# A decoder layer with a routed mixture on one core: five routing groups of 1, 2, 2, 2 and 1 tiles in place of four pairs

## The chip, the cores and the metric

The kernel runs on one core of a Trainium2 chip. The metric is the device time of one execution in microseconds. TensorE is PE, VectorE DVE, ScalarE ACT, GpSimd POOL and SyncE SP; each runs its own in-order queue of instructions, and they meet through semaphores.

## The reference, cut to what matters

The input `x` has 4 x 1024 tokens of width 256, the context 4 x 77 rows. Four residual parts follow each other:

```python
x = x + jnp.tanh(g_xattn[0]) * film(layernorm(x), ctx)        # tanh over (token, text row, channel), softmax, scale and shift
x = x + jnp.tanh(g_ffn[0]) * lora_linear(layernorm(x))
x = x + jnp.tanh(g_xattn[1]) * cross_attention(layernorm(x), ctx)   # 16 heads
x = x + jnp.tanh(g_ffn[1]) * mixture(layernorm(x))
```

where the mixture is

```python
topk_idx, tw = _route(x, router_w, bias)      # 4 of 16 experts, chosen within 2 of 4 expert groups
combine = (jax.nn.one_hot(topk_idx, E, dtype=tw.dtype) * tw[..., None]).sum(1)
h = jnp.einsum('td,edf->etf', x, gate_w)
u = jnp.einsum('td,edf->etf', x, up_w)
y = jnp.einsum('etf,efd->etd', jax.nn.silu(h) * u, down_w)
routed = jnp.einsum('etd,te->td', y, combine)
sh = jax.nn.silu(x @ sh_gate_w) * (x @ sh_up_w) @ sh_down_w
```

## The kernel before

**Steps and slots.** The 4096 tokens are 8 tiles of 512 tokens, each of NT = 4 chunks of 128. Work is laid out by hand in steps of 54 slots; the builder loops over steps (numbered from 0) and slots, and each engine's queue gets what is due in that slot, in that order. In step s the scan of tile s runs (77 x 2 tanh passes over 128 x 512 on ACT, L1251, and products with them on PE, L1020), and at the same time the front of tile s - 1: softmax and FILM at slots 1 to 6, the linear part, attention (scores at slots 31 to 41, their low halves on POOL, L852), the last norm at slot 45, routing scores at the end. Steps 8 and later have no scan, steps 9 and later no front.

**Choosing and placing.** In slot 4 of step s + 2, `choose` (L1531 on) picks each token's four experts for tile s. For a group of tiles, `place` (L1549 to L1582 on DVE) then counts tokens per expert, gives every (token, expert) pair a slot in blocks of 128 rows that belong to one expert each, writes the blocks' owners to `ids` and the slots to `slot_i`. POOL then scatters the rows of the group to `xs_rows` in HBM by indirect DMAs (L823), one per chunk and choice: 32 for two tiles, from slot 6 on, four in every third slot up to step 7 and two per slot after. The groups are four pairs of tiles, placed in steps 3, 5, 7 and 9 (the fourth, sixth, eighth and tenth). A group has 2 x 16 blocks of rows and E = 16 spare ones, 48 in all.

**Units.** A unit is 256 rows (two blocks) of a group, or one half of a shared expert for a tile. `plan` puts one in every third slot where a group has units left. PE makes gate and up products, ACT applies SILU (L1278), DVE multiplies (PROD, L1656, once for each unit), ACT rounds to the high half (L1270), POOL or, from step 8 on, DVE (L1650) makes the low half, PE the down product; its rows go to `y_rows` in HBM. Ahead of a unit SP loads its rows transposed (L674, six slots ahead; the first of a group waits for all of the group's scatters) and the two down matrices (L693). There are 4 x 24 routed and 32 shared units, 128 in all.

**Adding the rows.** After a group's units are stored, POOL gathers the four rows of each token, chunk by chunk: four indirect DMAs for each (L776). DVE adds them with their weights to a chunk of x (L1601). `COMB_AT` gives the first slot and the spacing of chunks for groups 0, 1 and 2; group 0 gathers into one buffer (`xscan`), the others into a ring of six. The chunk comes from `x_part` in HBM by two `xc` buffers, and goes out from them. The last group's eight chunks come after the last step: POOL waits for all stored rows, gathers, DVE adds straight into `x`, SP stores.

**Pace.** POOL keeps in step through `keep_pace`, a wait for the scan's products up to step 7 and for the units' up products after it.

## Time and profile before

| what | value |
|---|---|
| three runs | 1533.99, 1540.49, 1541.37 us, median 1540.49 |
| profiled execution | 1539.94 us, its span 1538.2 us |
| PE, DVE, ACT, POOL busy | 83%, 62%, 70%, 34% of the span |
| units | 128 |
| mean granted clock of PE | 0.937 |

The span runs from the first to the last instruction. Start times below are microseconds from its beginning. A share of DMA is the mean busy share of the core's 16 DMA engines; packets of one engine can overlap, so it can go over 1.

### The profile page before, as it was taken

How to read it: one execution, taken by the hardware profiler on the slowest of the kernel's cores; microseconds unless marked ns; L12 is line 12 of the kernel's file. 1: busy time of each engine (PE TensorE's matmuls, PEld its weight loads, DVE VectorE, ACT ScalarE, POOL GpSimd, SP SyncE). 2: the span in 40 equal slices, each digit the busy share in tenths (PEclk: the TensorE clock that was granted, in tenths of full speed). 3: DMA queues.
4: the chain of work that ended last, by engine and by line, in shares of the span. 5: the costliest groups of instructions: out<-in, count | busy, mean ns of one | idle time of the engine just before them, and what ended most of it. 6: DMA issues, size and time to landing. Idle time of an engine off the chain costs nothing.

```text
span 1538.2 us, 34591 instructions
## 1 busy us (share of the span) xinstructions
PE 1275.3 (83%) x11876; PEld 754.6 (49%) x11876; DVE 951.2 (62%) x2301; ACT 1080.4 (70%) x1781; POOL 527.8 (34%) x505
## 2 busy tenths in 40 slices
PE   5776776888588989998999899989997996979860
PEld 2212242334134555665465546555566675667750
DVE  7997648644853576468646785697448867323423
ACT  4998887786796989888988897887993352323320
POOL 1101022121273321324642545247435342704316
PEclk8878998988889999999999999999999999999985
DMA  7763702313131443355533564444447545679953
GB/s 210 228 198 90 170 1 69 106 37 88 35 110 42 118 123 105 73 148 153 174 93 108 160 175 116 126 115 141 111 122 199 172 118 139 211 184 256 285 170 119
DMA packets 234433, 207.59 MB, mean 135 GB/s; under 512 B 121945, under 2 KB 191137, under 8 KB 234273
## 3 DMA queue, kind: packets, MB, share of 16 engines
q1 hardware_dynamic: 210017, 160.29, 38.5%
q0 software_dynamic: 12288, 33.57, 7.1%
q10 hardware_dynamic: 11968, 11.54, 2.2%
q8 instruction: 108, 1.77, 0.5%
q14 instruction: 52, 0.43, 0.1%
HBM read 110.01 MB, written 70.16 MB: 117 GB/s over the span
## 4 chain that ended last, share of the span: by engine, by line
PE 47%; DVE 21%; ACT 20%; issue 6%; POOL 4%; DMA 2%; SPq 0%; POOLq 0%; DVEq 0%; ACTq 0%
ACT tanh_tiles L1251 17%; PE psF L1020 8%; PE psE L866 6%; PE psE L868 5%; PE psE L867 5%; PE psY L866 3%; PE psY L868 2%; PE psY L867 2%; PE psF L866 2%; PE psF L872 2%; POOL work L852 2%; PE psF L867 1%; PE psF L868 1%; PE psF L1190 1%; DVE xc L1601 1%
## 5 line engine op out<-in xcount | busy, mean ns | idle before, releaser
L1251 ACT ACTIVATE tanh_tiles<-feat,text_bias 128x512 f32<-128x512 f32 x1232 | 774.3, 713 | 65.4 <-DVE feat L1627 57.8
L1020 PE MATMUL psF<-tanh_tiles,wslide 128*32 128x512 f32 x2464 | 364.4, 652 | 61.1 <-ACT tanh_tiles L1251 60.5
L1270 ACT CAST hid<-tile 128x512 f16<-128x512 f32 x128 | 78.5, 614 | 135.5 <-DVE tile L1656 122.8
L799 POOL TENSOR_TENSOR hid<-tile,hid 128x512 f16<-128x512 f32 x76 | 88.5, 1165 | 229.4 <-ACT hid L1270 228.9
L1656 DVE TENSOR_TENSOR tile<-tile,psE 128x512 f32<-128x512 f32 x128 | 87.4, 683 | 127.4 <-PE psE L868 72.3
L866 PE MATMUL psY<-down,hid 128*128 128x256 f16 x512 | 141.5, 276 | 27.9 <-issue 12.4
L823 POOL DMA_INDIRECT xs_rows<-xs,slot_i x128 | 126.1, 985 | 99.3 <-issue 35.6
L852 POOL TENSOR_TENSOR work<-work 128x512 f16<-128x512 f32 (+1 forms) x80 | 95.6, 1198 | 156.2 <-DVE work L1797 156.2
L866 PE MATMUL psE<-xg,up_hi 128*128 128x128 f16 x768 | 146.2, 219 | 1.5 <-ACT tile L1278 1.3
L866 PE MATMUL psE<-xg,gate_hi 128*128 128x128 f16 x768 | 141.8, 220 | 6.4 <-issue 5.3
L1020 PEld LDWEIGHTS psF<-tanh_tiles,wslide 128*32 128x32 f32 x2464 | 53.4, 111 | 190.8 <-ACT tanh_tiles L1251 145.1
L867 PE MATMUL psE<-xg,up_hi 128*128 128x128 f16 x768 | 146.2, 219 | 0.0
L868 PE MATMUL psE<-xg,up_lo 128*128 128x128 f16 x768 | 145.9, 219 | 0.0
L868 PE MATMUL psE<-xg,gate_lo 128*128 128x128 f16 x768 | 141.9, 220 | 0.0
L867 PE MATMUL psE<-xg,gate_hi 128*128 128x128 f16 x768 | 141.9, 220 | 0.0
L868 PE MATMUL psY<-down,hid 128*128 128x256 f16 x512 | 140.9, 275 | 0.0
L867 PE MATMUL psY<-down,hid 128*128 128x256 f16 x512 | 140.8, 275 | 0.0
L1278 ACT ACTIVATE tile<-psE 128x512 f32<-128x512 f32 x128 | 75.6, 591 | 83.4 <-PE psE L868 81.2
L1797 DVE CAST work<-work 128x512 f16<-128x512 f32 (+1 forms) x80 | 55.1, 689 | 100.8 <-ACT work L1321 100.4
L1321 ACT ACTIVATE work<-psF 128x512 f32<-128x512 f32 (+1 forms) x80 | 47.0, 596 | 65.2 <-PE psF L1181 54.3
L866 PEld LDWEIGHTS psY<-down,hid 128*128 128x128 f16 x512 | 50.1, 98 | 86.7 <-issue 64.0
L776 POOL DMA_INDIRECT tanh_tiles<-y_rows,slot_i x64 | 62.1, 970 | 76.3 <-PE psE L868 58.9
(311 smaller groups left out, 2867.0 us busy)
## 6 DMA issues: line engine op xcount, KB each, us to landing
down<-down_split SPq DMA_DIRECT2D x208, 256.0 KB
y_rows<-hid SPq DMA_DIRECT2D x52, 256.0 KB, 2.5
xs_rows<-peakT SPq DMA_DIRECT2D x24, 512.0 KB, 6.3
y_rows<-tanh_tiles ACTq DMA_DIRECT2D x44, 256.0 KB, 2.6
down_split<-hid SPq DMA_DIRECT2D x18, 256.0 KB, 3.1
xscan<-in_x SPq DMA_DIRECT2D x8, 512.0 KB, 5.7
x<-in_x SPq DMA_DIRECT2D x8, 512.0 KB, 4.8
w_lin<-w_split SPq DMA_DIRECT2D x15, 256.0 KB, 2.9
```

What stands on the lines that cost most here:

```text
L776: pool.indirect_dma_start(dst[:, k], None, y_dram[g], bass.IndirectOffsetOnAxis(ap=slot_i[:, g % 3, c, k:k + 1], axis=0)).then_inc(rows_go ...
L799: pool.tensor_tensor(hid_lo[:, n], tile[:, v.n % 2], hid_hi[:, n], ALU.subtract).then_inc(glo_done, 1)
L823: pool.indirect_dma_start(xs_dram[g % 2], bass.IndirectOffsetOnAxis(ap=slot_i[:, g % 3, c, k:k + 1], axis=0), xs[:, c // NT, c % NT], None ...
L852: pool.tensor_tensor(p_lo[0:rows, k], p32[0:rows, m % 2], p_hi[0:rows, k], ALU.subtract).then_inc(p_lo_ready, 1)
L866: pe.matmul(out_, lh, rh, start=n == 0, stop=False)
L867: pe.matmul(out_, lh, rl, start=False, stop=False)
L868: last = pe.matmul(out_, ll, rh, start=False, stop=n == len(terms) - 1)
L1020: last = pe.matmul(psF[32 * j:32 * j + 32, RHO, :], wslide[:, c, 31 - g:63 - g], tanh_tiles[:, st.at(SETS, 2 * g + c) % HRING, j], start=g ...
L1251: act.activation(tanh_tiles[:, n % HRING, j], feat[:, c], ACT.Tanh, bias=text_bias[:, c, col:col + 1]).then_inc(h_ready, 1)
L1270: act.copy(hid_hi[:, n], tile[:, v.n % 2]).then_inc(ghi_done, 1)
L1278: act.activation(tile[:, v.n % 2], psE[:, 2 * v.n % 3], ACT.Silu).then_inc(silu_done, 1)
L1656: dve.tensor_tensor(tile[:, n], tile[:, n], psE[:, (2 * v.n + 1) % 3], ALU.mult).then_inc(g_done, 1)
```

## The change

The eight tiles are divided into five groups of 1, 2, 2, 2 and 1 tiles. They are placed in steps 2, 4, 6, 8 and 9 (the third, fifth, seventh, ninth and tenth). A group of one tile has 16 + 16 = 32 blocks, 16 units; a group of two 48 blocks, 24 units. `plan` takes units of the first group that has some left, from slot 36 of the step that places it on, and there is one step more (LAST). Two regions of `xs_rows` are used in turn, `ids` has three places in its ring, and a place in it is written again when the group three before has been read. Placing, scattering and gathering work on the columns of the group's own tiles. The four chunks of group 0 are added from slot 0 of step 6, those of group 1 as before in step 8, group 2's from slot 16 of step 9 on and group 3's from slot 27 of step 10 on, every four slots; the chunks of tiles 6 and 7 are added in `x` itself; the last group has four chunks.

```diff
-GROUPS = STEPS // 2
+TILES = [(0,), (1, 2), (3, 4), (5, 6), (7,)]
+GROUPS = len(TILES)
+PLACED = {ts[-1] + 2: g for g, ts in enumerate(TILES)}
 CHUNKS = 2 * NT
-BLOCKS = 48
-NPAIR = BLOCKS // 2
-ROWS_G = BLOCKS * P
-WORDS = NPAIR
+BLOCKS_OF = [len(ts) * TOK * TOPK // P + E for ts in TILES]
+PAIRS_OF = [n // 2 for n in BLOCKS_OF]
+FIRST_R = [sum(PAIRS_OF[:g]) for g in range(GROUPS)]
+REGION = [0, 1, 0, 1, 0]
+BLOCKS = max(BLOCKS_OF)
+REGION_ROWS = [P * max(n for n, at in zip(BLOCKS_OF, REGION) if at == r) for r in range(max(REGION) + 1)]
+PIECE = 512
+FILL_AT = (1, 2)
+WORDS = BLOCKS // 2
+IN_XSCAN = len(TILES[0]) * NT
+KEPT = STEPS - 2
 PLACE = 4
-LAST = STEPS + 2
+LAST = STEPS + 3
-PIECES = 12
-COMB_AT = [(6 * SLOTS, 5), (8 * SLOTS, 5), (10 * SLOTS, 5)]
+COMB_AT = [(6 * SLOTS, 5), (8 * SLOTS, 5), (9 * SLOTS + 16, 4), (10 * SLOTS + 27, 4)]
+def chunks(g):
+
+    return [t * NT + j for t in TILES[g] for j in range(NT)]
+
+
+def columns(g):
+
+    return (0, CHUNKS) if len(TILES[g]) == 2 else (TILES[g][0] % 2 * NT, (TILES[g][0] % 2 + 1) * NT)
+
+
+def last_unit(g):
+
+    return OF_R[FIRST_R[g] + PAIRS_OF[g] - 1]
...
-            if 6 <= u < 10 and s < LAST:
+            if 6 <= u < 10 and s - 2 < STEPS:
                 continue
-            behind, now = (s - 5) // 2, (s - 3) // 2
-            g = now if s % 2 == 0 or u >= 12 else behind
-            if 0 <= g < GROUPS and nxt[g] < NPAIR and s >= 2 * g + 3:
-                routed(s, u, g)
+            left = [g for g in range(GROUPS) if nxt[g] < PAIRS_OF[g] and (s, u) >= (TILES[g][-1] + 2, 12)]
+            if left:
+                routed(s, u, left[0])
...
-            g = (s - 3) // 2
-            return g if i == PLACE and s % 2 and 0 <= g < GROUPS else None
+            return PLACED.get(s) if i == PLACE else None
...
-                    sp.wait_ge(added, CHUNKS)
+                    sp.wait_ge(added, IN_XSCAN)
...
+            def store_chunk(n):
+
+                sp.wait_ge(added, n + 1)
+                t, j = n // NT, n % NT
+                if t < KEPT:
+                    sp.dma_start(ov[t][:, j], xc[:, n % 2]).then_inc(xc_stored[n % 2], 16)
+                else:
+                    sp.dma_start(ov[t][:, j], x[:, t % 2, j]).then_inc(final_stored, 16)
 
...
-                g = (s - 3) // 2
-                if s % 2 and 0 <= g < GROUPS and i >= SCATTER:
+                g = PLACED.get(s)
+                if g is not None and i >= SCATTER:
+                    lo, hi = columns(g)
                     if i == SCATTER:
-                        pool.wait_ge(xs_done, 2 * g + 2)
+                        pool.wait_ge(xs_done, TILES[g][-1] + 1)
                         pool.wait_ge(slots_ready, g + 1)
-                        if g < 2:
-                            pool.wait_ge(zero_filled, 16 * PIECES * (g + 1))
+                        held = [h for h in range(g) if REGION[h] == REGION[g]]
+                        if not held:
+                            pool.wait_ge(zero_filled[REGION[g]], 16 * REGION_ROWS[REGION[g]] // PIECE)
                         else:
-                            for v in [OF_R[(g - 1) * NPAIR - 1 - m] for m in range(XGRING)]:
+                            for v in [OF_R[last_unit(held[-1]).r - m] for m in range(XGRING)]:
                                 pool.wait_ge(xg_loaded[v.r % XGRING], 16 * (v.r // XGRING + 1))
-                    mine = [n for n in range(CHUNKS * TOPK) if scatter_slot(n, s) == i]
+                    mine = [n for n in range((hi - lo) * TOPK) if scatter_slot(n, s) == i]
                     if mine:
                         keep_pace(i, s)
                     for n in mine:
-                        c, k = n // TOPK, n % TOPK
-                        pool.indirect_dma_start(xs_dram[g % 2], bass.IndirectOffsetOnAxis(ap=slot_i[:, g % 3, c, k:k + 1], axis=0),
+                        c, k = lo + n // TOPK, n % TOPK
+                        pool.indirect_dma_start(xs_dram[REGION[g]], bass.IndirectOffsetOnAxis(ap=slot_i[:, g % 3, c, k:k + 1], axis=0),
...
             for m, count in enumerate(group_stored(GROUPS - 1)):
                 pool.wait_ge(y_stored[m], count)
-            for c in range(CHUNKS):
-                gather((GROUPS - 1) * CHUNKS + c)
+            for n in chunks(GROUPS - 1):
+                gather(n, GROUPS - 1)
...
 
-                n = g % 2
-                cols = CHUNKS * E
+                lo, hi = columns(g)
+                cols, blocks = (hi - lo) * E, BLOCKS_OF[g]
+                mine, wide = slice(lo, hi), hi - lo
                 dve.wait_ge(pos_ps, g + 1)
-                dve.wait_ge(xs_done, 2 * g + 2)
...
                 if g >= 3:
-                    dve.wait_ge(added, CHUNKS * (g - 2))
-                two = owner.rearrange("p (w b) -> p w b", b=2)
-                dve.scalar_tensor_tensor(out=ids[0:1, n], in0=two[:, :, 1], scalar=float(E), in1=two[:, :, 0],
+                    gone = last_unit(g - 3)
+                    dve.wait_ge(up_ps, gone.n + 1)
+                    for m in gone.entries:
+                        dve.wait_ge(down_loaded[m % 4], 16 * (m // 4 + 1))
+                    dve.wait_ge(added, chunks(g - 3)[-1] + 1)
+                two = owner[:, 0:blocks].rearrange("p (w b) -> p w b", b=2)
+                dve.scalar_tensor_tensor(out=ids[0:1, g % 3, 0:blocks // 2], in0=two[:, :, 1], scalar=float(E), in1=two[:, :, 0],
                                          op0=ALU.mult, op1=ALU.add).then_inc(ids_ready, 1)
...
+            def add_chunk(g, n):
+
+                t, j = n // NT, n % NT
+                if t < KEPT:
+                    dve.wait_ge(xc_loaded[n % 2], 16 * (n // 2 + 1))
+                    dst = xc[:, n % 2]
+                else:
+                    dve.wait_ge(y_used, OF_S[t, EX - 1, 1].y_used[1])
+                    dst = x[:, t % 2, j]
+                if g:
+                    dve.wait_ge(rows_got[buffer(n)], 16 * (gathers_before(n) + TOPK))
+                else:
+                    dve.wait_ge(gathered, 16 * TOPK * (n + 1))
+                add_rows(dst, rows_ring[buffer(n)] if g else xscan, g, n % CHUNKS).then_inc(added, 1)
```

## Rows read from the trace of the kernel before

**Rows 1.** The page, part 4: engines on the chain that ended last.
```profile
PE 47%; DVE 21%; ACT 20%; issue 6%; POOL 4%; DMA 2%; SPq 0%; POOLq 0%; DVEq 0%; ACTq 0%
```

**Rows 2.** Steps 2 to 10, tail: window, busy PE, PEld, DVE, ACT, POOL, PEclk, DMA, GB/s.
```profile
247.80:397.00 149.20, 116.98 (x779) 51.03 (x778) 84.84 (x227) 114.71 (x191) 30.07 (x27) 0.87 0.29 77
397.00:544.20 147.20, 118.45 (x971) 58.63 (x970) 85.96 (x229) 122.58 (x202) 60.32 (x54) 0.92 0.28 82
544.20:694.70 150.50, 144.23 (x1446) 86.80 (x1445) 89.82 (x224) 134.62 (x221) 37.72 (x30) 1.00 0.42 115
694.70:847.20 152.50, 145.02 (x1463) 87.26 (x1462) 99.11 (x247) 134.72 (x221) 68.82 (x62) 1.00 0.47 133
847.20:1002.00 154.80, 144.98 (x1446) 86.65 (x1444) 109.43 (x256) 134.87 (x221) 69.20 (x62) 1.00 0.51 144
1002.00:1161.00 159.00, 150.56 (x1507) 91.48 (x1505) 104.25 (x244) 134.21 (x219) 75.54 (x71) 0.99 0.41 120
1161.00:1280.60 119.60, 101.31 (x1085) 79.80 (x1083) 98.14 (x220) 46.22 (x74) 52.37 (x46) 0.97 0.62 170
1287.70:1391.20 103.50, 83.91 (x930) 68.73 (x931) 37.47 (x72) 27.39 (x48) 39.93 (x38) 0.93 0.66 187
1391.20:1483.50 92.30, 83.50 (x1022) 71.36 (x1021) 37.74 (x66) 28.65 (x51) 27.82 (x28) 1.00 0.99 252
1483.50:1538.20 54.70, 4.08 (x36) 3.16 (x34) 16.88 (x34) 2.38 (x4) 30.27 (x32) 0.57 0.41 125
```

**Rows 3.** The chain that ended last, step 9 and the end: start, us, what.
```profile
1345.44 2.43 DMA xs_rows<-xs,slot_i
...
1531.14 2.77 DMA feat<-y_rows,slot_i
```

**Rows 4.** Timeline of the tail, POOL's first two gathers: start, us, instruction [idle before].
```profile
1492.38 0.94 POOL L776 DMA_INDIRECT xscan<-y_rows,slot_i  x1 [41.83 <-DMA y_rows<-tanh_tiles]
1493.63 0.95 POOL L776 DMA_INDIRECT xscan<-y_rows,slot_i  x1 [0.30 <-issue]
```

**Rows 5.** Timeline of step 9 on DVE: the choice, and placing's first and last instruction.
```profile
1292.18 1.22 DVE L1531 TENSOR_REDUCE grank<-work 128x64 f32<-128x1024 f16 x1 [3.84 <-POOL work L794]
...
1295.22 0.17 DVE L1549 TENSOR_SCALAR work<-psF 128x16 f32<-128x16 f32 x1
...
1302.20 0.68 DVE L1582 TENSOR_REDUCE wk<-xn 128x32 f32<-128x512 f32 x1
```

**Rows 6.** Timeline of step 6 on POOL: the second chunk's first gather.
```profile
865.50 0.96 POOL L776 DMA_INDIRECT xscan<-y_rows,slot_i  x1 [4.15 <-DVE xc L1601]
```

**Rows 7.** Timeline of step 8: first and last of 28 gathers, choice, fifth addition, low half.
```profile
1169.03 1.10 POOL L776 DMA_INDIRECT tanh_tiles<-y_rows,slot_i  x1 [0.15 <-issue]
...
1172.54 1.21 DVE L1531 TENSOR_REDUCE grank<-work 128x64 f32<-128x1024 f16 x1
...
1221.97 0.94 POOL L776 DMA_INDIRECT tanh_tiles<-y_rows,slot_i  x1 [0.31 <-issue]
...
1225.50 2.04 DVE L1601 SCALAR_TENSOR_TENSOR xc<-xscan,wk,xc 128x256 f32<-128x256 f32 x4
...
1232.47 1.15 POOL L852 TENSOR_TENSOR work<-work 128x512 f16<-128x512 f32 x1 [9.55 <-DVE work L1797]
```

**Rows 8.** Timeline of step 9 on POOL: the first and the 28th scatter.
```profile
1303.09 1.45 POOL L823 DMA_INDIRECT xs_rows<-xs,slot_i  x1 [10.94 <-DVE slot_i L1581]
...
1338.40 0.96 POOL L823 DMA_INDIRECT xs_rows<-xs,slot_i  x1 [0.30 <-issue]
```

**Rows 9.** Timeline of step 9 on DVE: PROD of group 2's last, group 3's first unit.
```profile
1344.20 0.69 DVE L1656 TENSOR_TENSOR tile<-tile,psE 128x512 f32<-128x512 f32 x1 [2.84 <-PE psE L868]
...
1359.26 0.69 DVE L1656 TENSOR_TENSOR tile<-tile,psE 128x512 f32<-128x512 f32 x1 [1.40 <-PE psE L868]
```

**Rows 10.** Windows of the last steps, without and with gathers; columns as in rows 2.
```profile
1360.00:1391.00 31.00, 28.57 (x354) 24.65 (x354) 7.60 (x11) 10.13 (x18) 3.83 (x4) 1.00 0.81 210
...
1420.00:1440.00 20.00, 18.37 (x234) 15.90 (x232) 8.38 (x16) 6.05 (x11) 10.35 (x11) 1.00 1.21 288
```

138 lines of the change are left out of this document (62 added, 76 removed).

## The prediction

> **What bounds the kernel now.** I read the page first: the chain that ended last is divided between PE, DVE and ACT [rows 1], so no single engine explains the whole time. Next I read the table by step [rows 2], cut where `feat` is copied for the next tile (steps 2 to 7), and where the first unit of steps 9 and 10 begins. It shows three regimes.
>
> Steps 2 to 7 last 147 to 159 us each with ACT busy 83 to 89% of them (77% in step 2): the scan's tanh paces them, and units of the mixture lie mostly beside it. Step 8 has no tanh. It lasts 119.6 us, PE is busy 101.3 of it and DVE 98.1: the front of tile 7, an in-order chain through DVE, PE, ACT and POOL, has little slack. Steps 9 and 10 are units alone, 36 of them in 195.8 us. Then come 54.7 us with almost nothing on PE.
>
> The chain of waits says what holds the end [rows 3]: in step 9 the last scatter of group 3 lands, only then can the loads for its first unit go; at the end a gather of rows is what the last additions wait for. The timeline of that tail [rows 4] shows POOL issuing a gather every 1.25 us, 32 of them, 4 per chunk.
>
> **What a unit and a placing cost inside the tanh steps.** Steps 3 and 5 both place a group and have 8 and 16 units: 152.5 - 147.2 = 5.3 us for 8 units, 0.66 each. Steps 4 and 5 both have 16 units, only step 5 places: 152.5 - 150.5 = 2.0 us. Placing keeps DVE for 7.7 us from its first instruction to the last (1295.22 to 1302.88) [rows 5], so here about a quarter of a delay of DVE comes through (2.0 / 7.7 = 0.26); tanh covers the rest. Step 6 has 16 units, no placing and group 0's eight chunks: 154.8 - 150.5 = 4.3 us for these.
>
> **Steps 2 to 7 under the change.** The new order of units, worked out from the rules of the plan, has 8, 16, 8, 16, 16, 16 units in steps 2 to 7 (before 4, 8, 16, 16, 16, 16), 16 in step 8, and 18, 18 and 4 in steps 9, 10 and 11 (before 18 and 18). That is 136 units instead of 128, since every group has E = 16 spare blocks and there is one group more.
> - Step 2: four units and a placing, 2.6 + 2.0 = +4.6 us. The scatters share POOL with the key and value stage; step 7 of before has that mixture and no more than 159.0 us, so I add nothing for it.
> - Step 3: eight more units, no placing: +3.3. Step 4: the reverse, -3.3. Steps 5 and 7 lose a placing: -2.0 each.
> - Step 6: a placing +2.0, half of the chunks -2.2, and a new collision. Group 0's gathers use one buffer, each waits for the addition before it (4.15 us in the row) [rows 6], and here they stand in POOL's queue among 32 scatters. By the issue spacings I find two additions late by some 5 to 6 us, 11 us of DVE time, at 0.26: +2.9. Sum of the step +2.7.
>
> Together +3.3 us. Bounds: -2 if the units of step 2 and the collision are free, +11 if the collision's 11 us come through in full.
>
> **Step 8: the new collision.** Before, POOL has only group 1's gathers there [rows 7]: 28 stand ahead of the first low half of the scores (L852), and are issued from 1169.0 to 1222.9; L852 starts at 1232.5 when DVE is ready for it. The change puts group 3's placing and 32 scatters ahead of L852 too, two per slot in slots 6 to 21. The placing itself comes on DVE ahead of the FILM stage of tile 7, with no tanh as cover: +7 (the slots are there when the reduction of 1302.20 begins, 7.0 us after placing began). The choice begins at 1172.5, placing 3.0 us after a choice, so slots are ready at about 1172.5 + 3.0 + 7.0 = 1182.5 [rows 5, 7]. From there POOL must issue 32 scatters at 1.31 us (28 of them took from 1303.09 to 1338.40 in step 9 [rows 8]) and the 20 gathers that are left ahead of L852 at 1.25: 42 + 25 = 67 us, to about 1250. That is 17.5 us behind the 1232.5 of now. The fifth chunk's addition, at slot 29, waits as well: its gathers are issued by about 1237 and land some 4 us later, while the addition stood at 1225.5. Behind L852 on POOL stand the later gathers and low halves; behind the addition on DVE the casts of the scores; PE's P·V product waits for L852, and all of step 9's beginning for the end of that front. PE has 18 us idle in the step, of which it gains a little by running ahead, so I take +15. Bounds: 0 if the front's own waits swallow it, +22 if DVE's stall and POOL's add up.
>
> The Trainium skill, in "SBUF — State Buffer", section on the "DVE blocks DMA" trap, says that a DMA issued from GpSimd is starved of descriptors while a DVE instruction holds the shared port pair, which would stretch these scatters further. The rows do not show it: the last gather of the 28, issued in a step in which DVE is busy 0.82 of the time, took 0.94 us like those in the quiet tail [rows 2, 4, 7]; it comes back as a rival.
>
> **Steps 9 to 11.** Placing a group of one tile in step 9 has half of the columns: about -1.7 us. Now the gain: in step 9 the first unit of group 3 begins 15.1 us after the one before it (1344.20 to 1359.26) [rows 9], where others follow at 5.4; it waits for the last scatter, which lands at 1347.9 [rows 3]. With group 3 placed in step 8 its first units are long scattered, and group 4's first unit comes only in step 10: -9.7. Against it stand four more units, at 92.3 / 17 = 5.4 us, the pace of step 10: +21.5.
>
> Group 2's and group 3's chunks are added there at a spacing of four slots in place of five. POOL has room (5 us of gathers in some 7.2), DVE too. DMA engines are nearly full in that stretch: share 0.81 with units alone, 1.21 with gathers [rows 10], with units at about the same pace, and step 10's unit pace is PE's own. Of the shared `xc` buffers, two for 24 chunks, SP will wait a little longer. I take +2 (0 to +9, below). Sum of the steps: -1.7 - 9.7 + 21.5 + 2 = +12.1.
>
> The Trainium skill's "DMA: Bandwidth & Descriptors", section "Where 436 GB/s comes from", puts HBM's limit for one core at about 358 GB/s; the 288 GB/s of the row would then leave a quarter free and the +2 would be 0. The share of 1.21 in the row is why I keep the 2.
>
> **Tail.** The last group has 4 chunks, not 8: 16 gathers fewer at 1.25 us (1492.38 to 1493.63) [rows 4] = -20.1. What remains is the same: last unit, its store, landing, four gathers, additions, one output. Group 3's gathers (to slot 1 of step 11) are done long before the last unit is stored in slot 20.
>
> **Sum.** +3.3 + 15 + 12.1 - 20.1 = +10.3 us on the profiled execution's own 1539.94 gives 1550.2. That execution is 0.55 us under the median of three, so I predict 1551 us. Its own range is 1544 to 1558. Of this kernel 0.5% is 7.7 us, about what a measurement can tell from no change.
>
> **Rivals.**
> 1. Not slower: step 8 swallows the placing and the scatters. One mechanism, the slack of tile 7's front: the sum without the 15 is -4.7, 1536 us. For it: PE idles 18 us and POOL 67 us of that step, and tanh steps let only a quarter through. Against it: no tanh is left there, and POOL's sequence is fixed ahead of L852. It decides when less than 5 us of the 15 comes through. Chance 0.27.
> 2. Faster: besides that, the early units are free and late units run closer to PE's own pace, so that the -20 and the -9.7 remain against little more than the four units: about 1529. Chance 0.09.
> 3. DMA engines bind under the denser gathers: 25% more gather traffic on the 0.40 that gathers add to the share makes 1.31 of 1.21, 8% on some 20 units of 5.4 us, +9 in place of +2: 1558. For it, shares over 1; against it, units at 5.4 with and without gathers. Chance 0.10.
> 4. The port rule above: scatters stretched to the longest seen, 1.45 against 0.96 [rows 8], 32 x 0.5 = 16 us more in step 8: 1567. Only that one instruction speaks for it. Chance 0.04.
>
> Forecast 0.50. Of it about 0.1 falls within 0.5%, with most of the first rival. So slower by over 0.5% 0.54, within 0.30, faster by over 0.5% 0.16. The range of 8 in 10 is 1533 to 1563: it holds the forecast, the first rival and the third, and cuts the ends.
>
> **What would show it.** In the changed profile: eight PROD multiplications in step 2, 136 in all; steps 2 and 3 longer by some 8 us together, 4, 5 and 7 shorter by 2 to 3; step 8 at about 135 us, its first L852 after an idle POOL of zero, since the queue is late; no gap of 15 us in the units of step 9 apart from the one at the choosing and placing; four units after step 10; 16 gathers at the end, 35 us from the last PROD to the end in place of 54.7. The prediction fails if step 8 stays near 120 us (then 1536), if late units take clearly more or less than 5.4 us, or if a wait of SP for `xc` or of POOL for group 3's stored rows pushes the last units.

## The result, and the profile after

The changed kernel takes 1575.96 us (median of 8 runs, 1572.62 to 1579.98) against 1538.59 for the kernel before (8 runs, 1533.99 to 1542.56): 1.0244 of it, with a 95% interval of 1.0224 to 1.0263. It is slower, as forecast, but by 37 us and not by 10, and outside the predicted range. Its profiled execution took 1577.68 us with a span of 1575.5.

The chain that ended last, by engine (page, part 4, against [rows 1]):

```profile
PE 47%; ACT 19%; DVE 17%; POOL 6%; issue 6%; DMA 4%; SPq 1%; POOLq 0%; DVEq 0%; ACTq 0%
```

PE's share is what it was. DVE and ACT gave up 5 points between them; POOL and DMA took 4. That points at queues and transfers, and the windows and runs below say which.

The windows by step answer to [rows 2], with the same columns: steps 1 to 7, step 8, steps 9 to 11, tail. Steps 8 and 9 begin here at the choice (the TENSOR_REDUCE into `grank`), which is the same instruction in every kernel, and the window of steps 9 to 11 ends at the last PROD. Between step 7 and step 8 lie 11.5 us that are nearly the same in all.

```profile
120.10:252.00 131.90, 97.99 (x685) 40.43 (x684) 81.08 (x221) 102.11 (x169) 21.18 (x21) 0.88 0.30 73
252.00:408.90 156.90, 127.23 (x1017) 61.09 (x1016) 95.77 (x256) 122.82 (x202) 51.26 (x47) 0.91 0.42 116
408.90:559.50 150.60, 144.58 (x1446) 86.99 (x1445) 89.79 (x225) 134.63 (x221) 37.72 (x30) 1.00 0.37 102
559.50:704.70 145.20, 120.69 (x982) 57.96 (x981) 85.69 (x231) 123.77 (x203) 60.38 (x54) 0.92 0.33 94
704.70:855.20 150.50, 144.35 (x1446) 86.76 (x1445) 89.81 (x224) 134.62 (x221) 37.71 (x30) 1.00 0.39 106
855.20:1024.10 168.90, 149.31 (x1462) 88.56 (x1461) 106.08 (x263) 135.39 (x221) 85.06 (x78) 0.95 0.48 138
1024.10:1177.00 152.90, 148.70 (x1490) 90.95 (x1489) 94.48 (x222) 133.66 (x219) 44.06 (x39) 1.00 0.35 98
1188.50:1328.20 139.70, 109.92 (x1128) 85.47 (x1128) 101.33 (x247) 44.52 (x74) 84.23 (x76) 0.90 0.63 171
1328.20:1540.40 212.20, 183.54 (x2134) 153.55 (x2135) 91.98 (x176) 61.40 (x109) 80.09 (x80) 0.98 0.94 234
1540.50:1575.50 35.00, 4.15 (x35) 3.02 (x33) 9.05 (x18) 2.38 (x4) 15.17 (x16) 0.60 0.39 124
```

The kernel before, at the same two late cuts:

```profile
1172.50:1292.20 119.70, 101.82 (x1102) 79.76 (x1100) 93.97 (x225) 44.47 (x74) 49.52 (x44) 0.99 0.59 164
1292.20:1483.50 191.30, 163.58 (x1902) 136.76 (x1903) 74.56 (x136) 54.82 (x97) 63.51 (x64) 0.96 0.82 219
```

Three windows hold most of the loss: step 6 (168.9 against 154.8), step 8 (139.7 against 119.7) and steps 9 to 11 (212.2 against 191.3). In step 6 ACT is busy for the same 135 us as before, so the 14 us are idle time of the engine that paces the step. In step 8 ACT is busy for the same 44.5 us, and POOL goes from 49.5 to 84.2 us. DVE and PE are busy there for 7 and 8 us more: DVE has the placing, and PE's mean granted clock fell from 0.99 to 0.90.

Step 6, timeline of the two late additions of group 0 and the last gathers ahead of each, columns as in [rows 4]:

```profile
900.15 0.94 POOL L801 DMA_INDIRECT xscan<-y_rows,slot_i  x1 [0.30 <-issue]
...
904.52 2.04 DVE L1630 SCALAR_TENSOR_TENSOR xc<-xscan,wk,xc 128x256 f32<-128x256 f32 x4 [2.23 <-DMA xscan<-y_rows,slot_i]
...
917.96 0.94 POOL L801 DMA_INDIRECT xscan<-y_rows,slot_i  x1 [0.30 <-issue]
...
921.99 2.05 DVE L1630 SCALAR_TENSOR_TENSOR xc<-xscan,wk,xc 128x256 f32<-128x256 f32 x4 [6.81 <-DMA xscan<-y_rows,slot_i]
```

DVE stands still for 2.23 and 6.81 us, 9.0 together. These gathers stand in POOL's queue among the scatters of the step; comb0_late below tests whether that is the reason.

Step 8, timeline: the choice, the slots' cast, first and last scatter, the last gather ahead of the low half of the scores, the low half itself. They answer to [rows 7].

```profile
1188.51 1.21 DVE L1560 TENSOR_REDUCE grank<-work 128x64 f32<-128x1024 f16 x1
...
1198.42 0.18 DVE L1610 CAST slot_i<-work 128x32 int32<-128x32 f32 x1
...
1199.40 1.40 POOL L850 DMA_INDIRECT xs_rows<-xs,slot_i  x1 [3.92 <-issue]
...
1256.93 0.99 POOL L850 DMA_INDIRECT xs_rows<-xs,slot_i  x1 [0.30 <-issue]
...
1268.27 0.94 POOL L801 DMA_INDIRECT tanh_tiles<-y_rows,slot_i  x1 [0.30 <-issue]
1269.23 2.27 POOL L879 TENSOR_TENSOR work<-work 128x512 f16<-128x512 f32 x2
```

The low half, which waited 9.55 us for DVE before, now starts in the instant in which the last gather leaves POOL. It stands 1269.23 - 1188.51 = 80.7 us behind the choice; before it was 1232.47 - 1172.54 = 59.9. That is 20.8 us later, and the step is 20.1 longer. From the low half to the next choice it takes 59.7 us before and 59.0 after. So all of the loss lies ahead of the low half. The granted clock fell there too, from 0.97 to 0.85, while PE stood idle for longer; behind it it is 1.00 and 0.97, and that stretch is no longer than before. The clock can therefore be left out as a cause of its own.

The tail did what was forecast: 16 gathers, at 1.25 us,

```profile
1549.63 0.94 POOL L801 DMA_INDIRECT tanh_tiles<-y_rows,slot_i  x1 [26.04 <-DMA y_rows<-tanh_tiles]
...
1568.43 0.95 POOL L801 DMA_INDIRECT tanh_tiles<-y_rows,slot_i  x1 [0.30 <-issue]
```

and 35.0 us in place of 54.7. The 15.1 us gap of [rows 9] is gone as well. But further on in step 9 a new one has come, PROD to PROD 13.2 us where others follow at 5.4, and the chain of waits names what fills it, a load of `down` that took 6.82 us to land (3.1 is the page's median):

```profile
1398.40 0.69 DVE L1700 TENSOR_TENSOR tile<-tile,psE 128x512 f32<-128x512 f32 x1 [2.15 <-PE psE L895]
1411.62 0.68 DVE L1700 TENSOR_TENSOR tile<-tile,psE 128x512 f32<-128x512 f32 x1
```

```profile
1404.91 6.82 DMA down<-down_split
```

The load was not only slow to land but also late to leave: SP's queue held it for 3.57 us with the issue of a load of rows, which takes 1.25 at the median of these steps.

```profile
1400.62 3.57 SPq L694 DMA_TRANSPOSE xg<-xs_rows  x1
```

Earlier in step 9 stands a smaller gap, 9.4 us from the seventh to the eighth PROD behind the choice. There the collision of step 6 comes back: group 2's first gathers are due at slot 16, and leave POOL only behind the last of the 16 scatters. DVE waits 6.08 us for them.

```profile
1357.63 0.96 POOL L850 DMA_INDIRECT xs_rows<-xs,slot_i  x1 [0.30 <-issue]
1358.89 0.98 POOL L801 DMA_INDIRECT tanh_tiles<-y_rows,slot_i  x1 [0.30 <-issue]
...
1368.68 2.06 DVE L1630 SCALAR_TENSOR_TENSOR xc<-tanh_tiles,wk,xc 128x256 f32<-128x256 f32 x4 [6.08 <-DMA tanh_tiles<-y_rows,slot_i]
```

Waits from the choice of step 9 on (who waited, for what: us in total, times, longest), after and then before:

```profile
DVE xc L1630 <- DMA xc<-x_part: 24.5, 6, 10.0
SPq L733 <- DMA out_x<-xc: 19.0, 6, 5.9
PE psY L893 <- DMA down<-down_split: 8.8, 9, 2.6
```

```profile
DVE xc L1601 <- DMA xc<-x_part: 14.6, 4, 5.0
SPq L714 <- DMA out_x<-xc: 4.2, 3, 1.7
PE psY L866 <- DMA down<-down_split: 9.4, 2, 8.3
```

PE's wait for `down` is as long in total before, but 8.3 us of it are one wait.

### The profile page after: what moved, and what is told of

Read it like the earlier page. It is cut to its first block, busy times and chain, and to the rows that moved or that the text cites. A ratio compares the mean times of both kernels' runs of the same rounds, so it can differ in the third digit from the quotient of the medians.

```text
span 1575.5 us, 36091 instructions
## 1 busy us (share of the span) xinstructions
PE 1319.9 (84%) x12356; PEld 788.5 (50%) x12356; DVE 956.3 (61%) x2339; ACT 1096.3 (70%) x1805; POOL 538.6 (34%) x509
## 4 chain that ended last, share of the span: by engine, by line
PE 47%; ACT 19%; DVE 17%; POOL 6%; issue 6%; DMA 4%; SPq 1%; POOLq 0%; DVEq 0%; ACTq 0%
ACT tanh_tiles L1280 16%; PE psF L1048 9%; PE psE L893 6%; PE psE L895 5%; PE psE L894 5%; PE psY L893 3%; PE psY L895 2%; PE psY L894 2%; POOL xs_rows L850 2%; PE psF L893 2%; PE psF L899 2%; POOL tanh_tiles L801 2%; DMA down<-down_split 2%; PE psF L895 1%; PE psF L894 1%
## 5 line engine op out<-in xcount | busy, mean ns | idle before, releaser
L1299 ACT CAST hid<-tile 128x512 f16<-128x512 f32 x136 | 83.5, 614 | 168.1 <-DVE tile L1700 166.3
L893 PE MATMUL psY<-down,hid 128*128 128x256 f16 x544 | 150.4, 276 | 32.8 <-issue 11.9
L1700 DVE TENSOR_TENSOR tile<-tile,psE 128x512 f32<-128x512 f32 x136 | 92.8, 683 | 138.7 <-PE psE L895 70.9
L893 PE MATMUL psE<-xg,up_hi 128*128 128x128 f16 x832 | 160.7, 221 | 2.2 <-ACT tile L1307 1.8
L893 PE MATMUL psE<-xg,gate_hi 128*128 128x128 f16 x832 | 155.0, 222 | 7.8 <-issue 7.8
L894 PE MATMUL psE<-xg,up_hi 128*128 128x128 f16 x832 | 160.5, 221 | 0.0
L895 PE MATMUL psE<-xg,up_lo 128*128 128x128 f16 x832 | 160.1, 221 | 0.0
L895 PE MATMUL psE<-xg,gate_lo 128*128 128x128 f16 x832 | 155.3, 222 | 0.0
L894 PE MATMUL psE<-xg,gate_hi 128*128 128x128 f16 x832 | 155.2, 222 | 0.0
L895 PE MATMUL psY<-down,hid 128*128 128x256 f16 x544 | 149.8, 275 | 0.0
L894 PE MATMUL psY<-down,hid 128*128 128x256 f16 x544 | 149.7, 275 | 0.0
L1048 PEld LDWEIGHTS psF<-tanh_tiles,wslide 128*32 128x32 f32 x2464 | 54.2, 112 | 172.5 <-ACT tanh_tiles L1280 125.0
L1307 ACT ACTIVATE tile<-psE 128x512 f32<-128x512 f32 x136 | 80.4, 591 | 83.3 <-PE psE L895 79.5
L1836 DVE CAST work<-work 128x512 f16<-128x512 f32 (+1 forms) x80 | 54.2, 677 | 111.0 <-ACT work L1350 110.6
L801 POOL DMA_INDIRECT tanh_tiles<-y_rows,slot_i x80 | 81.1, 1013 | 54.3 <-DMA y_rows<-tanh_tiles 26.0
L893 PEld LDWEIGHTS psE<-xg,up_hi 128*128 x832 | 82.1, 99 | 28.5 <-issue 20.9
```

The costliest lines, as they stand in the source:

```text
L801: pool.indirect_dma_start(dst[:, k], None, y_dram[g], bass.IndirectOffsetOnAxis(ap=slot_i[:, g % 3, c, k:k + 1], axis=0)).then_inc(rows_go ...
L893: pe.matmul(out_, lh, rh, start=n == 0, stop=False)
L894: pe.matmul(out_, lh, rl, start=False, stop=False)
L895: last = pe.matmul(out_, ll, rh, start=False, stop=n == len(terms) - 1)
L1048: last = pe.matmul(psF[32 * j:32 * j + 32, RHO, :], wslide[:, c, 31 - g:63 - g], tanh_tiles[:, st.at(SETS, 2 * g + c) % HRING, j], start=g ...
L1299: act.copy(hid_hi[:, n], tile[:, v.n % 2]).then_inc(ghi_done, 1)
```

## The experiments

Lengths of the steps in each profiled execution, us, cut as above. Steps 1 and 2 are added up, since the same code divides them as 128.3 + 160.1 in one kernel and 132.3 + 157.3 in another.

```
                       1+2    3     4     5     6     7     8   9-11  tail
before               277.6 147.2 150.5 152.4 154.9 158.9 119.6 191.3  54.7
after                288.8 150.6 145.2 150.5 168.9 152.8 139.7 212.2  35.1
comb0_late           289.6 150.6 146.9 150.5 158.3 154.0 140.3 207.5  34.9
gather1of4           289.3 150.6 146.9 150.5 168.1 152.8 127.8 213.8  35.5
spacing5             288.4 150.6 145.2 150.5 168.2 152.8 140.6 206.8  36.8
xc_ring4             287.8 150.6 146.8 150.5 167.9 152.8 140.4 211.3  35.6
before_doses         280.7 155.9 151.3 164.7 154.9 159.0 119.7 192.0  54.8
last_split           276.7 145.6 150.5 152.4 155.0 159.1 125.9 224.2  34.7
after_mended         288.2 150.6 145.2 150.5 157.8 152.9 130.7 205.3  35.2
before_late_adding   276.0 145.6 150.5 152.5 156.4 158.9 122.5 196.7  55.3
before_add_in_9      277.6 147.2 150.5 152.5 155.1 159.0 113.1 197.0  54.9
after_add_in_9       288.1 150.6 144.0 150.5 157.5 152.8 121.4 206.5  35.8
units_of_step2_later 281.2 151.7 147.6 150.5 169.1 152.8 139.1 209.9  35.8
late_gather1of4      289.5 150.4 146.8 150.5 168.1 152.8 140.3 202.1  35.2
```

Each row is one profiled execution. Where kernels have the same code, the rows show how far a length moves by itself: steps 1 and 2 take 276.0 to 280.7 us in the kernels of before's kind, and steps 9 to 11 take 207.5 to 213.8 in after, comb0_late, gather1of4 and units_of_step2_later.

Two tables from the timelines help to read steps 8 and 9. Step 8 falls into two parts, up to the first low half of the scores, which POOL makes, and from there to the next choice, which waits for a ranking on POOL (us):

```
                     choice to low half   low half to choice
before                     59.9                59.7
after                      80.7                59.0
gather1of4                 68.1                59.7
last_split                 66.2                59.7
after_mended               62.5                68.2
before_late_adding         54.2                68.3
before_add_in_9            54.2                58.9
after_add_in_9             62.5                58.9
```

Steps 9 to 11: from the choice to the 12th PROD, from the seventh PROD to the eighth, and mean distance of PRODs from the 12th to the last (us):

```
                     choice to 12th   7th to 8th   mean behind the 12th
before                    67.1            3.9            5.40
after                     60.0            9.4            5.64
comb0_late                60.0            8.2            5.46
gather1of4                58.8            8.4            5.74
xc_ring4                  58.8            8.3            5.65
units_of_step2_later      60.1            8.3            5.55
spacing5                  60.9            9.8            5.40
after_mended              59.5            8.9            5.40
last_split                56.2            3.9            5.42
before_late_adding        69.2            3.9            5.54
late_gather1of4           56.2            5.6            5.40
```

**comb0_late.** Group 0's chunks are moved behind the scatters of step 6.

```diff
-COMB_AT = [(6 * SLOTS, 5), (8 * SLOTS, 5), (9 * SLOTS + 16, 4), (10 * SLOTS + 27, 4)]
+COMB_AT = [(6 * SLOTS + 28, 4), (8 * SLOTS, 5), (9 * SLOTS + 16, 4), (10 * SLOTS + 27, 4)]
```

> The changed kernel with group 0's four chunks gathered from slot 28 of step 6 on, every four slots, after the 32 scatters instead of among them. Theory: step 6 grew from 154.8 to 168.9 us because the gathers stand in POOL's queue among the scatters, and DVE's additions, late for that, delay the front in full. Then step 6 shrinks by 8 to 12 us, to 157 to 161, and the kernel to about 1566. Rival: the 14 us are the placing and the pressure of scatters on the low halves, whatever the gathers do. Then step 6 stays within 3 us of 168.9.

Measured: 1564.7 us, 1.0189 of before (1.0155 to 1.0223). Step 6:

```profile
856.10:1014.40 158.30, 147.08 (x1462) 88.61 (x1460) 107.99 (x262) 134.81 (x221) 85.03 (x78) 0.99 0.51 147
```

Same work, same busy time of POOL, and 10.6 us shorter, within the 8 to 12 expected. The place of the gathers among the scatters is the cause of these 10.6. What is left, 158.3 against 154.9 before, is 3.4 us for the placing and the chunks.

**gather1of4.** Group 1 gathers one of its four rows per token; three rows of each are left out of the loads (the additions still run).

```diff
-                for k in range(TOPK):
+                for k in range(1 if g == 1 else TOPK):
...
```

> The changed kernel with only the first of the four gathers of each chunk of group 1, in step 8; DVE still adds four rows, three of them whatever stands in the buffer, so the output lacks three quarters of group 1's routed part. POOL's queue ahead of the first low half of the scores in step 8 falls from 52 to 37 indirect DMAs after the placing. Theory: POOL's queue holds tile 7's front by 13 to 14 us, the placing by 7; then step 8 (choice to choice) falls from 139.7 to 126 to 128 us. Rival 1: the DMA traffic or the placing and additions on DVE do it, and POOL's queue is beside the point; then it stays above 135. Rival 2: the front has no slack and the gathers of before cost too; then it falls to or below 120.

Measured: 1563.36 us (two runs, 1558.78 and 1567.94), 1.017 (1.0122 to 1.0218). Step 8, and its first low half:

```profile
1189.10:1316.80 127.70, 107.08 (x1128) 85.23 (x1128) 101.46 (x246) 44.48 (x74) 61.14 (x52) 0.92 0.59 159
...
1257.12 1.15 POOL L883 TENSOR_TENSOR work<-work 128x512 f16<-128x512 f32 x1 [6.76 <-DVE work L1840]
```

24 gathers fewer, 11.9 us less. The low half waits for DVE again, as before the change, and comes 8.2 us later than it did there. So POOL's queue is worth 11.9 of the 20.1 us, and the other 8.2 come over DVE, where the placing was put at 7. The two kernels without any gather in step 8 agree: 62.5 us to the low half with a placing and 54.2 without.

**spacing5.** Late chunks at five slots, as before the change.

```diff
+COMB_AT = [(6 * SLOTS, 5), (8 * SLOTS, 5), (9 * SLOTS + 16, 5), (10 * SLOTS + 27, 5)]
```

> The changed kernel with groups 2 and 3 added every five slots instead of four, from the same slots. Theory: the denser chunks cost 8 to 10 us in steps 9 to 11 (from the choice of step 9 to the last PROD 212.3 us, with 21.7 of it for the four units more), through SP's waits for the two chunk buffers and the late down loads behind them; then 212.3 falls to 205 to 208. Rival: only the number of chunks in the units' steps counts, not their spacing; then it stays within 2 us of 212.

Measured: 1571.48 us, 1.0221 (1.0195 to 1.0247). Steps 9 to 11 take 206.8 us, as the theory had it, but after and three kernels with its code from the choice of step 9 on lie between 207.5 and 213.8, and by whole times the kernel can't be told from after or from xc_ring4. The trace says more than the times. DVE's wait for loads of `xc` fell from 24.5 to 10.3 us, and behind the 12th unit the units follow at 5.40 us, as in the kernel before; after_mended, with the same spacing, shows the same 5.40, and the five traces with four slots 5.46 to 5.74. So the spacing is the likely cause of what is lost behind the 12th unit, about 6 us. It is not a proof: before_late_adding, also at five slots, has 5.54. The gap ahead of the eighth unit is untouched, 9.8 us, since the first slot is the same.

**xc_ring4.** Four `xc` buffers in place of two, with their semaphores.

```diff
-        xc = sb("xc", [P, 2, D])
+        xc = sb("xc", [P, 4, D])
...
```

> The changed kernel with four chunk buffers (xc) instead of two, spacing as it is. Theory A: SP waits for a chunk's store before the load two chunks later, and the loads of rows and down matrices stand behind it; with four buffers these waits (19.0 us of SP in steps 9 to 11) go and the 212.3 us from the choice of step 9 to the last PROD fall by 4 to 8. Theory B: the DMA engines themselves are full (share 1.0 and more) and the buffers do not matter; then it stays within 2 us.

Measured: 1571.34 us, 1.0216 (1.0189 to 1.0244), steps 9 to 11 211.3 us. SP's wait for stores of `xc` is gone from the list of waits, yet DVE's for the loads is not:

```profile
DVE xc L1630 <- DMA xc<-x_part: 28.6, 7, 12.3
```

So the buffers are not what holds the additions. The longest of these waits, 12.26 us, is not a slow transfer alone. SP's queue stood for 9.59 us in the issue of one load of rows (1.3 at the median), the load of `xc` left behind it at 1505.59, and DVE had been waiting for 5.5 us by then.

```profile
1494.34 9.59 SPq L694 DMA_TRANSPOSE xg<-xs_rows  x1
...
1505.59 0.42 SPq L733 DMA_DIRECT2D xc<-x_part  x1
...
1512.39 2.04 DVE L1630 SCALAR_TENSOR_TENSOR xc<-tanh_tiles,wk,xc 128x256 f32<-128x256 f32 x4 [12.26 <-DMA xc<-x_part]
```

Why an issue takes that long was not tried.

**before_doses.** The kernel before, with 16, 8 and 24 fills of `xc` put on DVE in steps 3, 4 and 5, to measure how much of a delay comes through.

```diff
+                if i == 13 and s in DOSE:
+                    for _ in range(DOSE[s]):
+                        ad.link(dve.memset(xc[:, :, :], 0.0))
```

> The kernel before with idle work on DVE in slot 13, as the kernel adds a chunk: 16, 8 and 24 clears of the unused chunk buffers in steps 3, 4 and 5, each waiting for the one before it. It asks how much of a delay of DVE comes through in a step with tanh. The prediction took 0.26 of it, from a placing of 7.7 us that lengthens a step by 2.0. Theory now: the slack is an amount, not a share: the first 6 us or so are free, what is over comes through in full, and comes on top of a placing's delay in steps 3 and 5. Then a dose of d us lengthens step 4 by d - 6 or nothing, steps 3 and 5 by nearly d. Rival: a share of a quarter; then step 5 grows by a quarter of its dose.

Two of the fills, and the windows of steps 3 to 5:

```profile
434.46 0.48 DVE L1670 MEMSET xc<- 128x512 f32 x1 [0.17 <-DVE x L1774]
435.12 0.48 DVE L1670 MEMSET xc<- 128x512 f32 x1 [0.17 <-DVE xc L1670]
```

```profile
399.40:555.20 155.80, 120.48 (x971) 59.82 (x970) 93.25 (x245) 122.74 (x202) 60.29 (x54) 0.90 0.26 77
555.20:706.50 151.30, 144.76 (x1447) 86.90 (x1445) 92.36 (x232) 134.59 (x221) 37.92 (x30) 1.00 0.43 114
706.50:871.20 164.70, 147.95 (x1462) 88.45 (x1461) 109.14 (x270) 134.82 (x221) 68.78 (x62) 0.97 0.44 122
```

A fill occupies 0.66 us, so the doses are 10.6, 5.3 and 15.8 us. They cost 8.7, 0.8 and 12.3. A share of a quarter would give 2.7, 1.4 and 4.1. So a share of a quarter is out. What fits is an amount: the first 2 to 5 us vanish (4.5 in step 4, 1.9 and 3.5 in steps 3 and 5, which place a group as well), and the rest comes through. Whether all of the rest does is not shown, since each step had one dose only. (1561.35 us, 1.0142, 1.0102 to 1.0182.)

**last_split.** Only the last pair is divided: groups of 2, 2, 2, 1 and 1 tiles.

```diff
-TILES = [(0,), (1, 2), (3, 4), (5, 6), (7,)]
+TILES = [(0, 1), (2, 3), (4, 5), (6,), (7,)]
-COMB_AT = [(6 * SLOTS, 5), (8 * SLOTS, 5), (9 * SLOTS + 16, 4), (10 * SLOTS + 27, 4)]
+COMB_AT = [(6 * SLOTS, 5), (8 * SLOTS, 5), (10 * SLOTS, 5), (10 * SLOTS + 41, 4)]
```

> The changed kernel with groups of 2, 2, 2, 1 and 1 tiles, placed in steps 3, 5, 7, 8 and 9; groups 0 and 1 are added as in the kernel before, group 2 from slot 0 of step 10 every five slots, group 3's four chunks from slot 41 of step 10 every four. So the last pair alone is split. Worked out from the measured terms: steps 2 to 7 as before (0); step 8 has a placing of one tile and 16 scatters: +6 from the placing and 0 to 4 from POOL; steps 9 to 11 have 44 units in place of 36, +43, less 9 for the wait of group 3's first unit and 2 for the smaller placing; tail -19.7. Sum +19 to +23: 1557 to 1561 us. Rival: the eight units more are cheaper late than 5.4 us each, as there is less to add beside them: below 1552.

Measured: 1558.34 us, 1.0127 (1.0098 to 1.0156). The short tail is there (-20.0), step 8 pays 6.3 for placing one tile (half as many scatters), and steps 9 to 11 grow by 32.9. The time is within the 1557 to 1561 expected. The short tail can be had without the costs of steps 1, 2 and 6, and is still outweighed by the eight units more.

**after_mended.** What had been learned so far, put together: group 0 late, group 1's chunks from slot 42 of step 8, four buffers of `xc`, four of `slot_i` and `wk`, late chunks at five slots.

```diff
+COMB_AT = [(6 * SLOTS + 28, 4), (8 * SLOTS + 42, 2), (9 * SLOTS + 16, 5), (10 * SLOTS + 27, 5)]
...
```

> The changed kernel with four things mended together: group 0's chunks from slot 28 of step 6 every four slots; a ring of four for slots and weights, which lets group 1's chunks go to slots 42 to 56 of step 8, every two, behind the low halves; four chunk buffers; groups 2 and 3 every five slots. Theory: step 6 falls by 10.6 us as measured, step 8 by the 12 of POOL's queue and by up to 8 more, since eight additions leave the front as well (to 119 to 127 us), and steps 9 to 11 rise by 0 to 6 for additions and gathers that now stand there, less up to 5 for spacing and buffers: 1545 to 1556 us. It stays slower than the kernel before, because of eight units more at 5.4 us late or a part of it early against 19.7 at the tail. Rival: with the collisions gone it is as fast as the kernel before or faster, below 1541.

Measured: 1552.23 us, 1.0085 (1.0057 to 1.0114). Step 8 gives back 9 us and not the 13 to 20 expected. The low half does come 18.2 us earlier (62.5 us behind the choice and not 80.7), but from there to the next choice it takes 68.2 us in place of 59.0: the gathers that were moved now stand ahead of the next product on POOL. The next run shows it.

**before_late_adding.** The same move of group 1's chunks, and the four `xc` buffers, in the kernel before.

```diff
-COMB_AT = [(6 * SLOTS, 5), (8 * SLOTS, 5), (10 * SLOTS, 5)]
+COMB_AT = [(6 * SLOTS, 5), (8 * SLOTS + 42, 2), (10 * SLOTS, 5)]
...
```

> The kernel before with four chunk buffers, and group 1's eight chunks added from slot 42 of step 8 on every two slots, behind tile 7's scores, in place of slots 0 to 35. Theory: in step 8 the front of tile 7 has no slack, so eight additions of 2 us and their waits that leave it shorten step 8 by 8 to 16 us; in step 9 the last gathers stand ahead of group 3's scatters on POOL and cost up to 6 of it: 1525 to 1535 us. Rival: step 8 is bound by PE (101 us busy of 119.6) and what leaves DVE gives nothing: 1537 or more, if the scatters come later too.

Measured: 1545.76 us over 12 runs, 1.0036 (1.0017 to 1.0054). The expectation failed: step 8 is 2.9 us longer, not shorter. POOL shows why:

```profile
1241.02 1.16 POOL L852 TENSOR_TENSOR work<-work 128x512 f16<-128x512 f32 x1 [8.41 <-DVE work L1797]
...
1287.63 0.95 POOL L776 DMA_INDIRECT feat<-y_rows,slot_i  x1 [0.30 <-issue]
1288.59 2.13 POOL L793 TENSOR_TENSOR work<-work,lower 128x1024 f16<-128x1024 f16 x1
```

The low half again waits for DVE only. It comes 5.7 us earlier than before. But L793, the ranking that the choice of step 9 waits for, starts as the last of a dense row of gathers leaves, and from the low half to the choice it takes 68.3 us in place of 59.7. The queue was moved from one product to the next.

**before_add_in_9.** Group 1's chunks wholly into step 9, in the kernel before.

```diff
-COMB_AT = [(6 * SLOTS, 5), (8 * SLOTS, 5), (10 * SLOTS, 5)]
+COMB_AT = [(6 * SLOTS, 5), (9 * SLOTS + 22, 5), (10 * SLOTS + 10, 5)]
```

> The kernel before with group 1's eight chunks added in step 9 (gathers from slot 22, every five, behind the 32 scatters) instead of step 8, and group 2's from slot 10 of step 10. Theory: in the run with the adding at the end of step 8, the low halves came 8 us earlier against the choice before, and this was lost again because twelve and more gathers stood ahead of the copy of the rows and of the ranking on POOL. With no gather in step 8 these 8 to 14 us stay: step 8 falls from 119.6 to 106 to 112 us, steps 9 to 10 rise by 0 to 5 for denser DMA, 1527 to 1536 us. Rival: step 8 is bound by PE and the gain is below 4 us, eaten by steps 9 and 10: 1537 or more.

```profile
1172.90:1286.00 113.10, 99.66 (x1101) 79.15 (x1099) 77.92 (x192) 44.59 (x74) 20.80 (x14) 1.00 0.46 120
1286.00:1483.00 197.00, 164.70 (x1901) 137.46 (x1902) 87.08 (x164) 54.83 (x97) 94.51 (x96) 0.95 0.91 243
```

Measured: 1540.16 us over 12 runs, 1.0004 (0.9982 to 1.0026). Step 8 gains 6.5 us, not 8 to 14, and steps 9 to 11 lose 5.7, with 32 more gathers among the units and the DMA share up from 0.82 to 0.91.

**after_add_in_9.** The same in the mended kernel.

```diff
+COMB_AT = [(6 * SLOTS + 28, 4), (9 * SLOTS + 14, 5), (10 * SLOTS, 4), (10 * SLOTS + 36, 4)]
...
```

> The mended changed kernel (slots ring of four, four chunk buffers, group 0's chunks late in step 6) with group 1's chunks in step 9 from slot 14 every five, group 2's from slot 0 of step 10 every four, group 3's from slot 36 every four. Theory as for the kernel before: step 8 falls from 130.7 to 115 to 120 us (the 106 to 112 plus a placing of 7); 16 more chunks' DMA stand in steps 9 to 11, 205.3 becomes 205 to 214: 1535 to 1550 us. Rival: no gain in step 8, or DMA engines bind so that steps 9 to 11 take over 215.

```profile
1295.40:1501.90 206.50, 183.31 (x2134) 153.18 (x2135) 101.30 (x197) 61.45 (x109) 111.06 (x112) 0.98 1.04 270
```

Measured: 1549.16 us, 1.0072 (1.0043 to 1.0101). With no gathers in it step 8 takes 121.4 us, scatters and placing included; 115 to 120 had been expected. The profiled execution (1539.84) is the fastest of six that reach up to 1555.56, so its table row flatters this kernel by some 9 us.

**units_of_step2_later.** Group 0's units may begin in step 3 only.

```diff
+            left = [g for g in range(GROUPS) if nxt[g] < PAIRS_OF[g] and (s, u) >= ((TILES[g][-1] + 2, 12) if g else (3, 0))]
```

> The changed kernel with group 0's four units of step 2 put into the first four free slots of step 4; placing and scattering of step 2 stay. Steps 1 and 2 together took 277.6 us in the kernel before and 288.8 in the changed one. Theory A: placing and scattering in a step with the key and value stage cost 6 us, as step 7 gained 6.1 when its placing went, and the four units 2.6 to 5: steps 1 and 2 then take about 284. Theory B: the units cost nearly all, as their row and down loads meet the clearing of the second region: about 278. Theory C: the placing costs all: 288. Step 4 grows from 145.2 by about 2.6.

```profile
248.80:399.90 151.10, 115.26 (x787) 49.33 (x786) 91.11 (x249) 114.84 (x191) 46.28 (x43) 0.88 0.35 96
```

Measured: 1571.39 us, 1.0204 (1.0165 to 1.0243). Steps 1 and 2 shrink by 7.6 of the 11.2 us that they had gained. The 3.6 us that stay would be the placing and its 16 scatters, but 281.2 lies close to the 276.0 to 280.7 that kernels without them show, so they can be anything from 0.5 to 5. Step 4, which takes the four units over, gives back 2.4. So a unit costs about 1.9 us in step 2 and some 0.6 in step 4 (step 4 varies by 3 us between kernels with the same code).

**late_gather1of4.** Groups 2 and 3 gather one of four rows; three are left out.

```diff
-                for k in range(TOPK):
+                for k in range(1 if g in (2, 3) else TOPK):
...
```

> The changed kernel with only the first of the four gathers of each chunk of groups 2 and 3; the chunk loads, additions and stores stay, so the output lacks three quarters of these groups' routed part. From the choice of step 9 to the last PROD six runs with that part of the changed kernel as it is, or nearly, took 207 to 214 us; by the unit counts, 202. Theory A: the gathers' traffic and their place ahead of the additions make the difference; then 200 to 204, and the kernel 1564 to 1570. Theory B: SP's waits for the chunk buffers make it, gathers or not; then 206 or more.

```profile
1326.20:1528.30 202.10, 182.33 (x2134) 153.09 (x2135) 92.36 (x176) 61.68 (x109) 31.14 (x33) 0.98 0.82 216
```

```profile
DVE xc L1634 <- DMA xc<-x_part: 6.4, 5, 2.1
PE psY L897 <- DMA down<-down_split: 1.5, 2, 1.0
```

Measured: 1566.46 us, 1.0175 (1.0142 to 1.0209). With the same units, the same additions and the same stores, steps 9 to 11 are 10.1 us shorter (9.5 by the medians of all runs) and the waits for loads of `xc` and `down` are much smaller. The count of units alone says 191.3 - 1.7 - 9.7 + 21.5 = 201.4. So the gathers made 212 of it, in two places: 3.8 us up to the 12th unit (60.0 against 56.2), where the first ones stand behind the scatters, and 6.4 us behind it. Both their place in POOL's queue and their traffic were thinned here, so this run alone doesn't part the two. It takes out 48 gathers, where the change had put 32 more into these steps.

## Why the prediction was wrong

The direction was right, and so were the tail and the queue of step 8; the sum was short by 27 us (37.3 of span against 10.3). Step 6 was short by 11.3, steps 9 to 11 by 8.8, steps 1 and 2 by 6.6 and step 8 by 5.1; steps 4 and 7 gave 6.1 more than forecast. Term by term:

```
                                   forecast  measured  by
steps 1 and 2                         +4.6     +11.2   units 7.6, the rest 3.6
step 3 / step 4 / step 5         +3.3/-3.3/-2.0  +3.4/-5.3/-1.9  windows
step 6                                +2.7     +14.0   collision 10.6
step 7                                -2.0      -6.1   windows
step 8                               +15       +20.1   POOL 11.9, DVE 8.2
steps 9 to 11                        +12.1     +20.9   gathers 10.1
tail                                 -20.1     -19.6   windows
```

**The step that failed first: "about a quarter of a delay of DVE comes through (2.0 / 7.7 = 0.26); tanh covers the rest".** It was made from one delay of 7.7 us and then used as a share of a longer one: the collision's "11 us of DVE time, at 0.26: +2.9". The collision itself was read rightly: DVE waited 9.0 us, and 10.6 us came through, not 2.9. before_doses shows how wrong the share was: 5.3 us of delay cost 0.8, 10.6 cost 8.7 and 15.8 cost 12.3. A small amount is free and most of what is beyond it is paid for. That the placing of step 6 had used up the cover is an argument; in the doses' steps with a placing 1.9 and 3.5 us were still free. The bound of +11 was named, but the forecast took the low end, and no rival carried it.

**Steps 1 and 2.** "2.6 + 2.0 = +4.6" took the price of a unit from steps 3 and 5 and of a placing from steps 4 and 5. In step 2 a unit costs 1.9 us, not 0.66. What placing and scatters cost there isn't clear of the spread (3.6, from 0.5 to 5). Beside the key and value stage of step 7 a placing of two tiles costs more than the 2.0: the step, which loses one, is 6.1 us shorter. Step 7 of before, which had all this and took 159.0 us, was in fact a warning against "I add nothing". The two errors partly cancel: +6.6 and -4.1. Why a unit of step 2 costs so much was not tried.

**Step 8.** The queue was worked out well: POOL is done with it 77.5 us behind the choice by the forecast, and 80.7 as measured. Its 52 indirect DMAs took 69.8 us in place of 67, since a few stood out (the longest 1.89 us). To these 3.2 us come the 2.5 then taken off because PE "gains a little by running ahead": 20.8 us of lateness became 20.1 us of step, nearly one for one. The 18 us in which PE is idle gave next to nothing back.

**Steps 9 to 11.** **This is the other step that failed.** Placing and the vanished wait for group 3 stand as forecast: -11.4 together, and with the gathers thinned out the 12th unit comes 10.9 us earlier than before (56.2 against 67.1). So do the four units, which take 21.5 us from PROD to PROD. The "+2" for the denser gathers measured 10.1, by late_gather1of4. The sentence it rested on, that SP would "wait a little longer" for `xc`, had the wrong holder: with four buffers SP's wait for stores went and DVE's for the loads stayed. What the forecast left out is that group 2's first gathers stand behind the scatters of step 9 (3.8 us), the collision that it had found for step 6. The rest, 6.4 us, is a few late loads at four slots a chunk. The third rival had the size, +9, but not the form: units are not all 8% slower, most follow at 5.4 us and single gaps of 9 to 13 us stand between them.

**The tail**, the one large gain, came as worked out (-20.1, measured -19.6).

**Rivals.** The first (step 8 swallows the placing) and the second (faster) are out: nothing was swallowed. The third held as a term. The fourth is out: within a run of scatters in step 8 they follow at 1.28 us at the median, and the longest single indirect DMA of that step took 1.89 us. The Trainium skill, "SBUF — State Buffer", on the "DVE blocks DMA" trap, says that GpSimd can't write the descriptors of its DMAs while DVE runs an operation in a two-port mode. The trace shows no such stretch with DVE busy 101.3 of 139.7 us; whether one of DVE's operations ran in that mode no run shows. For the late steps the Trainium skill's "DMA: Bandwidth & Descriptors", section "Where 436 GB/s comes from", gives about 358 GB/s as the limit of HBM for one core. Late loads cost 6 us here at 234 GB/s and a DMA share of 0.94, well below that figure. Nor does the mean share say when they come: spacing5 lost nothing there at 239 GB/s and 0.91. (At the 288 GB/s of the prediction's row that figure would leave a fifth free, not a quarter.)

**The range** was too narrow. The upper bounds stood beside their terms (11 for steps 2 to 7, 22 for step 8, 9 for the gathers); together they make 11 + 22 + 19.1 - 20.1 = +32.0, about 1572 us, and they were met together: 15.3 for steps 1 to 7, 20.1 and 20.9. The range was drawn from one mishap at a time.

## What to carry to other kernels

Don't scale a small delay's cost up to a long one. Here the cover under the pacing engine was nearer to an amount of 2 to 5 us than to a share, so add up the delays of a stage first and take the cover off once. When indirect DMAs are put ahead of a product in one engine's in-order queue, count them at their issue spacing up to the instruction that others wait for. Moving them later pays where nothing that others wait for stands behind them: 10.6 us in step 6. In step 8 it took them from the low half and put them before the ranking or into the units: 9 us for the changed kernel's step 8, and nothing for the kernel before. A finer division of the last group did shorten the tail by 20 us, but it brought the spare blocks of one more group (four late units, 21.5 us), so such a split pays only where the added units cost less time than the tail gives back.
